# Layer 1's attention and its output stage as one stage, by pairs of neighbouring tiles of rows

### Which function is being tuned?

```python
h = _layernorm(x, axis=-1) * (1 + ca) + sa
# _L1_attn_ref: one head of 128, causal
qkv = jnp.einsum('bnd,ed->bne', h, w_qkv)
q, k, v = jnp.split(qkv, 3, axis=-1)
sim = jnp.einsum('bid,bjd->bij', q, k) * 128 ** -0.5
sim = jnp.where(causal[None], sim, -jnp.finfo(sim.dtype).max)
out = jnp.einsum('bij,bjd->bid', jax.nn.softmax(sim, axis=-1), v)
x = x + ga * (jnp.einsum('bnd,od->bno', out, w_out) + b_out)
h = _layernorm(x, axis=-1) * (1 + cb) + sb
x = x + gb * _L1_ffn_ref(h, ...)
```

### Which lines change?

`layer0_out` also stores each finished piece of `x2` to a tensor in memory, `x2_rows`. `layer1_attention` and `layer1_out` become one stage, `layer1`. The tasks are ordered by quads: two pairs of neighbouring tiles of one batch, a long pair and a short one, in turn. A pair is a unit of 256 rows. The transposed probabilities of a unit are kept side by side (in the space of `x2` and in free space of `attn`), and the product with the values takes the values as weights and 256 columns of probabilities moving, which gives the output already turned. The unit is projected, and its residual rows are loaded from `x2_rows` (a ring of 6) with the bias added on GpSimd instead of by a matmul; the scaling by the softmax's sum moves into the sum with the residual on VectorE. The rest of a unit's output work is put on the engines' queues 1 to 6 tasks behind the unit's second task. The exponential of a task is one instruction, with one sum. The additions of the offset row and the whole gain are on GpSimd.

Removed lines are left out where they are the body of `layer1_attention` or `layer1_out` above.

```diff
--- before.py
+++ after.py
+            for n in range(NB):
+                for b in range(B):
+                    sp.wait_ge(x2_made, 2 * n + b + 1)
+                    sp.dma_start(x2_rows[b].rearrange("(k c n) d -> c k n d", c=P, n=NB)[:, :, n, :], x2[:, n, b, :, :]).then_inc(x2_out, 16)
...
-def layer1_attention(nc, sems, keep, aoT, v1):
-    ident, h1T, w1T, tri = keep
+def layer1(nc, sems, keep, x2_rows, x2_out, out):
+    ident, h1T, w1T, tri, rowmod, woT, last_rows, pT_long, pT_short, v1 = keep
...
+        QUADS = [(0, 0), (0, 1), (1, 0), (1, 1), (0, 2), (0, 3), (1, 2), (1, 3)]
+        TASKS = [(b, t) for b, i in QUADS for t in (NT - 1 - 2 * i, 2 * i, NT - 2 - 2 * i, 2 * i + 1)]
+        N = len(TASKS)
+        chunks = [-(-(t + 1) // TB) for _, t in TASKS]
+        before = [sum(chunks[:u]) for u in range(N + 1)]
+        UNITS_1 = [tuple(sorted((4 * q + s, 4 * q + s + 2), key=lambda u: TASKS[u][1])) for q in range(len(QUADS)) for s in range(2)]
+        NU = len(UNITS_1)
+        X_RING = 6
+        H_RING = 4
...
+        UPFRONT = len(FILLS)
+        LATER = {u: range(UPFRONT + 2 * u, UPFRONT + 2 * u + 2) for u in range((len(FILLS) - UPFRONT) // 2)}
+        SLOTS = N + 6
         TURNS = []
+        for u in range(N):
+            TURNS += [("keys", before[u] + g) for g in range(chunks[u])] + [("fill", f) for f in LATER.get(u, ())]
...
+        def unit_of(u):
+            return 2 * (u // 4) + u % 2
+        def second_task(r):
+            return 4 * (r // 2) + r % 2 + 2
+        def due(v, lag):
+            return [r for r in range(NU) if second_task(r) + lag == v]
+        def pT(r):
+            return (pT_long, pT_short)[r % 2][:, (r // 2) % 2, :, :]
...
+        @block.sync
+        def _(sp):
+            def rows(r, mem):
+                b, t = TASKS[UNITS_1[r][0]]
+                return mem[b, P * t:P * (t + 2), :].rearrange("(k p) d -> p k d", p=P)
+            def load(r):
+                if r >= X_RING:
+                    sp.wait_ge(stored[r % X_RING], 16 * (r // X_RING))
+                sp.dma_start(xr[:, r % X_RING, :, :], rows(r, x2_rows)).then_inc(xr_in[r % X_RING], 16)
+            sp.wait_ge(x2_out, 16 * B * KV)
+            for r in range(X_RING - 1):
+                load(r)
+            for r in range(NU):
+                sp.wait_ge(res_made, r + 1)
+                sp.dma_start(rows(r, out), xr[:, r % X_RING, :, :]).then_inc(stored[r % X_RING], 16)
+                if r + X_RING - 1 < NU:
+                    load(r + X_RING - 1)
+            for n in range(X_RING):
+                sp.wait_ge(stored[n], 16 * len(range(n, NU, X_RING)))
...
+            def multiply(r):
+                low, high = UNITS_1[r]
+                b, t = TASKS[low]
+                pe.wait_ge(taken, before[max(low, high) + 1])
+                if r:
+                    pe.wait_ge(x3_made, 2 * r)
+                for kt in range(t + 1):
+                    pe.matmul(out_bank[:, 0:2 * P], v1[:, b, kt, :], pT(r)[:, kt, :], start=kt == 0, stop=False)
+                pe.matmul(out_bank[:, P:2 * P], v1[:, b, t + 1, :], pT(r)[:, t + 1, P:2 * P], start=False, stop=True) \
+                    .then_inc(multiplied, 1)
+            def project(r):
+                b = TASKS[UNITS_1[r][0]][0]
+                pe.wait_ge(ao_taken, r + 1)
+                for k in range(2):
+                    ins = pe.matmul(out_bank[:, D * k:D * (k + 1)], aoT[:, r % 2, P * k:P * (k + 1)], woT[:, b, :], start=True, stop=True)
+                ins.then_inc(projected, 1)
             score(0)
             score(1)
+            for u in range(SLOTS):
+                if u < N:
+                    turn(u, 0)
+                    if u + 2 < N:
+                        score(u + 2)
+                    if chunks[u] > 1:
+                        turn(u, 1)
+                for r in due(u, 2):
+                    project(r)
+                if u < N:
+                    for g in range(2, chunks[u]):
+                        turn(u, g)
+                for r in due(u, 1):
+                    multiply(r)
+                for n in LATER.get(u, ()):
+                    wait_for_bank(("fill", n))
+                    fill(n, bank_of(("fill", n))[:, :])
...
+                dve.tensor_reduce(mx[:, u:u + 1], scores[:, 0:w], AX.X, ALU.max).then_inc(maxed, 1)
                 dve.wait_ge(maxed, u + 1)
+                dve.tensor_scalar(nm[:, u:u + 1], mx[:, u:u + 1], -(INNER ** -0.5), None, ALU.mult).then_inc(negated, 1)
+            def moments(which, r, src, made, count):
+                dve.wait_ge(made, count)
+                for k in range(2):
+                    dve.bn_stats(st[:, which, r % 2, k, :], src[:, k, :]).then_inc(ln_stats[which], 1)
+                dve.wait_ge(ln_stats[which], 2 * r + 2)
+                if r >= 2:
+                    dve.wait_ge(shift_made[which], r - 1)
+                for k in range(2):
+                    dve.bn_aggr(mv[:, which, r % 2, k, :], st[:, which, r % 2, k, :]).then_inc(ln_done[which], 1)
+            def add_attention(r):
+                dve.wait_ge(exped, max(UNITS_1[r]) + 1)
+                dve.reciprocal(rl[:, r, :], ls[:, r, :]).then_inc(inverted, 1)
+                dve.wait_ge(inverted, r + 1)
+                dve.wait_ge(xb_made, r + 1)
+                dve.wait_ge(projected, r + 1)
+                for k in range(2):
+                    dve.scalar_tensor_tensor(out=xr[:, r % X_RING, k, :], in0=out_bank[:, D * k:D * (k + 1)], scalar=rl[:, r, k:k + 1],
+                                             in1=xr[:, r % X_RING, k, :], op0=ALU.mult, op1=ALU.add).then_inc(x3_made, 1)
+                moments(0, r, xr[:, r % X_RING, :, :], x3_made, 2 * r + 2)
+            def add_shift(r):
+                h = hr[:, r % H_RING, :, :]
+                b = TASKS[UNITS_1[r][0]][0]
+                dve.wait_ge(hs_made, r + 1)
+                dve.tensor_tensor(h, h, rowmod[:, 3, b, :].unsqueeze(1).broadcast_to([P, 2, D]), ALU.add).then_inc(h2_made, 1)
+                moments(1, r, h, h2_made, r + 1)
+            def add_branch(r):
+                dve.wait_ge(yg_made, r + 1)
+                dve.wait_ge(x3b_made, r + 1)
+                dve.tensor_tensor(xr[:, r % X_RING, :, :], xr[:, r % X_RING, :, :], hr[:, r % H_RING, :, :], ALU.add) \
+                    .then_inc(res_made, 1)
             maximum(0)
             maximum(1)
+            for u in range(SLOTS):
                 if u + 2 < N:
                     maximum(u + 2)
+                for r in due(u, 2):
+                    add_attention(r)
+                for r in due(u, 4):
+                    add_shift(r)
+                for r in due(u, 6):
+                    add_branch(r)
...
+            def exponential(u):
+                r, w = unit_of(u), P * (TASKS[u][1] + 1)
+                k = UNITS_1[r].index(u)
+                act.wait_ge(negated, u + 1)
+                if u >= 2:
+                    act.wait_ge(turned, before[u - 1])
+                act.activation(p1[:, u % 2, 0:w], region(u)[:, 0:w], ACT.Exp, bias=nm[:, u:u + 1], scale=INNER ** -0.5,
+                               accum_out=ls[:, r, k:k + 1]).then_inc(exped, 1)
+            def take(u, g):
+                n, w, r = before[u] + g, width(u, g), unit_of(u)
+                k = UNITS_1[r].index(u)
                 act.wait_ge(turned, n + 1)
...
+                if r >= 4:
+                    act.wait_ge(multiplied, r - 3)
+                act.activation(pT(r)[:, TB * g:TB * g + w // P, P * k:P * (k + 1)],
+                               bank_of(("keys", n))[:, 0:w].rearrange("p (j q) -> p j q", q=P), ACT.Copy).then_inc(taken, 1)
+            def take_ao(r):
+                act.wait_ge(multiplied, r + 1)
+                if r >= 2:
+                    act.wait_ge(projected, r - 1)
+                act.activation(aoT[:, r % 2, :], out_bank[:, 0:2 * P], ACT.Copy).then_inc(ao_taken, 1)
+            def centre(which, r, dst, src, done):
+                act.wait_ge(shift_made[which], r + 1)
                 for k in range(2):
+                    ins = act.activation(dst[:, k, :], src[:, k, :], ACT.Identity, bias=shift[:, which, r % 2, k:k + 1],
+                                         scale=rs[:, which, r % 2, k:k + 1])
                 ins.then_inc(done, 1)
+            exponential(0)
+            act.wait_ge(x2_out, 16 * B * KV)
+            for u in range(SLOTS):
+                if u < N:
+                    take(u, 0)
+                if u + 1 < N:
+                    exponential(u + 1)
+                for r in due(u, 3):
+                    if r >= H_RING:
+                        act.wait_ge(res_made, r - H_RING + 1)
+                    centre(0, r, hr[:, r % H_RING, :, :], xr[:, r % X_RING, :, :], hn_made)
+                for r in due(u, 5):
+                    centre(1, r, hr[:, r % H_RING, :, :], hr[:, r % H_RING, :, :], yn_made)
+                if u < N:
+                    for g in range(1, chunks[u]):
```

(221 more changed lines are left out.)

113 lines of the change are left out of this document (14 added, 99 removed).

### Where does the old version spend its time?

One profiled execution on the slowest core, in us unless ns is written; L12 is line 12 of the kernel. 1 busy time (PEld: TensorE's weight loads), 2 busy tenths in 40 slices (PEclk: granted clock), 3 DMA queues, 4 the chain that ended last, 5 costly groups with the idle time before them and its releaser, 6 DMA issues. The chain is left out here.

```text
span 2282.1 us, 45663 instructions
## 1 busy us (share of the span) xinstructions
PE 2114.3 (93%) x16684; PEld 927.0 (41%) x16684; DVE 1758.6 (77%) x4030; ACT 1551.3 (68%) x3249; POOL 654.6 (29%) x1219
## 2 busy tenths in 40 slices
PE   6799999999999999999999999999999698989983
PEld 5143333333333333333333333333332287567731
DVE  3888888888888888888888888888885277244477
ACT  2078787877878787878787787878787445146633
POOL 2214142332313232414233231313211044000077
PEclk8599999999999999999999999999999799999955
DMA  5230312222121303031222212130200300000001
GB/s 150 41 63 11 67 25 52 38 39 50 27 50 32 65 12 71 10 67 24 54 38 40 50 27 50 32 64 8 45 2 2 103 0 0 1 1 2 1 28 46
DMA packets 129528, 84.74 MB, mean 37 GB/s; under 512 B 90273, under 2 KB 119073, under 8 KB 129313
## 3 DMA queue, kind: packets, MB, share of 16 engines
q1 hardware_dynamic: 129312, 81.91, 18.2%
HBM read 26.81 MB, written 16.78 MB: 19 GB/s over the span
## 5 line engine op out<-in xcount | busy, mean ns | idle before, releaser
L755 ACT ACTIVATE probs<-b_bank 128x512 f32<-128x512 f32 (+1 forms) x2304 | 1171.8, 578 | 347.2 <-PE b_bank L915 336.1
L632 DVE TENSOR_REDUCE m_part<-a_bank 128x1 f32<-128x512 f32 (+3 forms) x2048 | 1190.5, 634 | 153.1 <-PE a_bank L885 111.0
L915 PE MATMUL b_bank<-q_pack,k_pack 34*128 34x512 bf16 (+7 forms) x5120 | 920.8, 348 | 4.4 <-DMA q_pack<-m_rows 2.9
L885 PE MATMUL a_bank<-k_pack,q_pack 64*128 64x512 bf16 (+3 forms) x2560 | 811.1, 357 | 54.3 <-DVE m_part L632 30.7
L957 PE MATMUL acc<-probs,v_tile 128*32 128x512 f32 (+3 forms) x5120 | 586.7, 539 | 3.1 <-POOL probs L498 0.8
L915 PEld LDWEIGHTS b_bank<-q_pack,k_pack 34*128 34x128 bf16 (+1 forms) x5120 | 310.6, 94 | 511.9 <-ACT probs L755 436.3
L885 PEld LDWEIGHTS a_bank<-k_pack,q_pack 64*128 64x128 bf16 x2560 | 226.0, 94 | 343.7 <-DVE m_part L632 209.7
L498 POOL TENSOR_SCALAR_AFFINE_SELECT probs<-probs 128x512 f32<-128x512 f32 (+1 forms) x192 | 151.7, 790 | 609.7 <-ACT probs L755 609.6
L629 DVE CUSTOM_DVE_ANT_0 a_bank<-a_bank,mask_a 128x128 f32<-128x128 f32 (+3 forms) x512 | 241.8, 512 | 66.7 <-PE a_bank L885 66.7
L957 PEld LDWEIGHTS acc<-probs,v_tile 128*32 128x32 f32 x5120 | 107.8, 108 | 174.8 <-issue 117.8
L895 PE MATMUL a_bank<-future,pick 64*128 64x128 bf16 x1024 | 134.4, 219 | 0.0
(11 more groups left out here) (199 smaller groups left out, 1869.9 us busy)
## 6 DMA issues: line engine op xcount, KB each, us to landing
q_pack<-part SPq DMA_DIRECT2D x384, 64.0 KB, 2.3
k_pack<-part SPq DMA_DIRECT2D x192, 64.0 KB, 2.3
headT<-scratch SPq DMA_DIRECT2D x80, 128.0 KB, 4.0
scratch<-qkvT SPq DMA_DIRECT2D x16, 512.0 KB, 2.8
xg<-in_L_attn_x SPq DMA_DIRECT2D x16, 256.0 KB, 2.8
scratch<-qkvT SPq DMA_DIRECT2D x32, 128.0 KB, 2.7
q_pack<-m_rows SPq DMA_DIRECT2D x256, 2.0 KB
x<-in_L_attn_x SPq DMA_DIRECT2D x4, 1024.0 KB, 11.6
```

The lines of the kernel that those rows point to most:

```text
L632: dve.tensor_reduce(out, bank[:, 0:w], AX.X, ALU.max).then_inc(a_maxed, 1)
L755: act.activation(probs[:, n % P_RING, h, at:C], b_bank[bank_no(("B", n, h))][:, at:C], ACT.Exp, scale=HD ** -0.5) \
L885: ins = pe.matmul(a_bank[at % A_RING][:, 0:w], q_pack[buf][rows, hp, 0, q:q + P], k_pack[buf][rows, 0, C * c:C * c + w], start=True, stop= ...
L915: ins = pe.matmul(b_bank[bank_no(slot)][:, at:at + C - q], k_pack[par][rows, n2, P * kt:P * (kt + 1)], q_pack[par][rows, h // 2, n2, C * j ...
```

### What were the times without the change?

| | |
|---|---|
| time, median of 3 runs | 2284.77 us (2280.68 to 2285.26) |
| the profiled execution's own time | 2283.89 us, span 2282.1 us |
| PE busy in the span | 2114.3 us (93%) |
| DVE busy | 1758.6 us (77%) |
| ACT busy | 1551.3 us (68%) |
| POOL busy | 654.6 us (29%) |

### What happened to the run time?

Change in run time: -2.3%.

The changed kernel took 2232.42 us (median of 4 runs, 2229.49 to 2235.07), the kernel before 2284.61 us beside it: ratio 0.9774, 95% interval 0.9759 to 0.979, so 52 us or 2.3% faster. The forecast was 2209 us in a range of 2180 to 2250 us.

The account below looks back on a forecast made before the run. TensorE was taken to set the merged stage's pace: start at 1993 us + 170 us of work + 20 us of waits + 24 us of tail = 2207 us, plus 2 us of time over the span, giving 2209 us, range 2180 to 2250 us.

Parts of the forecast that it names:

- overlap: Layer 1's tasks (171 us, TensorE-bound) and output stage (118 us, GpSimd and VectorE busy): the second kind of work goes under the first.
- what limits the stage: Merged layer 1 stage: TensorE still sets the pace with about 170 us, against VectorE about 123 and ScalarE about 115 us.
- GpSimd's work: Merged stage: GpSimd's 86.7 us plus 40 more large operations at 1.43 us, 144 us in all.
- the transfers of the residual: Merged stage: the residual's store and reloads are off the path, as transfers are nearly idle there.
- values as weights save nearly nothing: Values products on TensorE: about 0.46 us for 256 columns against 0.26 us for 128, half as many, saving a few us.
- the tail: Behind the last product: one unit's chain of two layernorms, gain and store, some 24 us.
- the waits between the engines: Merged stage: waits across four in-order engines (one output bank, scores ahead by two tasks) cost some 20 us.
- TensorE's own work: Merged stage: values products save a few us, last turns about 4 us, projection adds 15 us, leaving about 170 us.
- The forecast's rival: Merged stage: waits of GpSimd's small operations halve TensorE's clock, most of 170 us doubles, about 2330 us; chance of slower 0.04.

### Why was the prediction right, and where it was short?

**Main cause, as forecast: overlap.** Before the change the tasks took 171 us with GpSimd idle, and the output stage 118 us with TensorE at about half its clock. The merged stage took 240 us and the kernel 2232.4 us, 52 us less than before. With the same instructions, but all output work behind the last task, the kernel took 2323.2 us: the overlap is worth 91 us. That pays for the rest of the change, which by itself costs time: the tasks alone grew from 171 to 179 us and the output work alone from 118 to 150 us, and -90 + 8 + 32 = -50 us from the stages' lengths, near the measured -52.

**Right: what limits the stage.** The forecast said that TensorE would set the pace, that GpSimd's work would grow to some 144 us but fit under it, and that the transfers of the residual would not count. TensorE was busy for 179 of 220 us, more than any other engine. GpSimd had 126 us (its large operations took 1.27 to 1.34 us where 1.43 was used, and its small ones 49 us in all where they had taken 57), and of all waits only one of 3.9 us was for a residual load.

**Right in size: values as weights save nearly nothing.** The forecast said a few us. Its own prices (0.26 and 0.46 us a product, each with the modelled end of a group in it) would give 8 us for 128 products of 256 columns and 16 of 128 in place of 272 of 128 columns, but its sum left 1.5 us (160.5 - 4 + 15 = 171.5, taken as 170). The 1.5 us are nearer. In the kernel before, eight instructions (four products) began at 2102.03 us, and the next group at

```profile
2102.92 0.60 PE L1422 MATMUL turn_bank<-ident,p 128*128 128x128 f32 x4
```

so a product of 128 columns takes 0.22 us from start to start, and one of 256 takes 0.43 us. That makes 60 us before and 59 us after. No run has this part of the change alone; with the output work set apart, TensorE was busy for 158 us in the tasks, and for 160.5 us before the change.

**Right: the tail.** 24 us were forecast behind the last product, 21 us were measured (2212.4 to 2233.3).

**Mis-sized: the waits between the engines.** The sum had 20 us for TensorE's waits. TensorE was idle for 41 of 220 us. The trace names 39 us: 18.2 for copies of probabilities that ScalarE could not make while it stood at a centring for GpSimd's shift, 12.3 for the output bank, held until VectorE had finished a maximum of another task, and 8.9 for exponentials. Runs confirm the first two. With the centrings put behind the copies the kernel took 2220.1 us, and 2219.3 us with no wait for GpSimd's deviation at all; with the projection and the sum with the residual ahead of the next scores and maximum it took 2217.0 us; with both orders 2211.9 us, 20.5 us less than the changed kernel by the medians and 18 us by the ratios. The median had missed the forecast by 23 us. Most of this gain is queue order and not work: TensorE was busy for 176.5 us of 197 in that kernel, idle for 20.5 us as the sum had it, and busy for 178.7 of 220 in the changed one. Term by term, the profiled execution of the changed kernel lay 26 us above the sum: 21 us more waits and 9 us more work of TensorE, 3 to 4 us less tail. The third wait did not yield to smaller pieces: with the exponential in pieces of 512 keys the kernel took 2239.2 us, 6.8 us more, as ScalarE got 22 us more work.

**Mis-sized by less: TensorE's own work.** The forecast had 170 us, and TensorE was busy for 178.7 us. The granted clock (the share of 2.4 GHz) was 0.94 in the merged stage and 0.98 in the tasks before, so more of it ran at 1.2 GHz. Two equal score products (4 instructions of 512 columns) in the chain of waits show the difference:

```profile
2119.91 2.99 PE score_banks L1470 x4
...
2137.61 1.73 PE score_banks L1470 x4
```

The slow one came after a stretch in which TensorE had stood idle for 2.82 us, waiting for a copy (columns of the last three lines: stretch, us, then PE, PEld, DVE, ACT and POOL busy, PEclk, DMA share, GB/s):

```profile
2118.82 1.09 PE L1491 MATMUL turn_bank<-ident,p 128*128 128x128 f32 x4 [2.82 <-ACT x L1624]
...
2115.00:2120.00 5.00, 2.18 (x14) 1.90 (x12) 4.71 (x11) 2.01 (x5) 4.50 (x7) 0.81 0.34 105
2120.00:2125.00 5.00, 5.00 (x11) 2.89 (x11) 2.00 (x4) 3.21 (x6) 4.84 (x7) 0.51 0.00 0
2125.00:2130.00 5.00, 5.00 (x27) 4.30 (x26) 1.54 (x5) 0.77 (x2) 2.46 (x5) 1.00 0.00 0
```

After 2.2 busy us of 5, TensorE had half its clock for most of the next 5 us, although it was busy then, and the full clock again in the 5 us behind. The Trainium skill, "TensorE: Matmul & The Clock Gate", Part 1, says that the low rate is the gate's default and activity releases it; the trace agrees in these rows. The forecast's rival, that most of the stage would fall to half the clock, did not come true: such stretches were short. So a wait cost more than its own length. When ScalarE did not wait for GpSimd's deviation, and nothing in TensorE's queue was changed, TensorE was idle for 10 us less and also busy for 4 us less, at a granted clock of 0.96; with the centrings behind the copies its busy time was 173.8 us, as short. An estimate from the means, if TensorE was busy at the low clock throughout: (1 - 0.94) x 220 - (1 - 0.98) x 171 = 10 us more than in the tasks before. The two kernels show about 4 of the 8.7 us; no run took the clock alone, so how much of the rest is the clock's stays open.

**Also open:** which part of the change makes the tasks alone 8 us longer. The trace of the kernel with the output work set apart says where the time is: TensorE waited 13.1 us for exponentials, against 8.5 us before the change, and 6.4 us for copies of probabilities, against none, while its busy time was 2 us less. The whole-unit products, the new order of the tasks and the single exponential came together; of these only the last was undone, and only in the merged stage, where that made the kernel slower.

### What carries over to other kernels?

Two stages in a row that are limited by different engines can be worth merging even where the merged form has more work: here 90 us of overlap paid for 40 us of extra length. In each slot of a queue, put first the work that the limiting engine waits for, be it a copy that it reads or the step that frees a bank it needs, and behind it the work that itself waits for a slower helper engine: two such changes of order were worth about 20 us together. Alone they gave 12 and 15 us, so such gains overlap; measure them together.

### What did the runs show of the hardware?

Some of VectorE's sums of two tiles in SBUF got longer when GpSimd worked at the same time. The sum with the branch took 0.66 us in the median and up to 1.70 us:

```profile
L1584 DVE TENSOR_TENSOR xr<-xr,hr x16: 656/659/1695, 2060.4 to 2229.5; 128x512 f32<-128x512 f32 x16
```

The longest started 0.12 us behind a product of GpSimd (start, us, engine):

```profile
2064.82 1.27 POOL L1697 TENSOR_TENSOR hr<-hr,rowmod 128x512 f32<-128x512 f32 x1 [2.48 <-ACT hr L1638]
2064.94 1.70 DVE L1584 TENSOR_TENSOR xr<-xr,hr 128x512 f32<-128x512 f32 x1
```

The product ends at 2066.09 us and the sum at 2066.64 us. That looks as if it had begun when GpSimd was done, and not as if both had shared a rate. The Trainium skill, "SBUF — State Buffer", Who interferes with whom, says that a VectorE instruction with two SBUF inputs contends with a GpSimd instruction that reads SBUF, and that the pair of ports they share is an exclusive lock. The trace agrees here (1.70 us = 1.15 + 0.55, near the wait and one undisturbed sum of 0.66), and again where VectorE adds the offset row, 0.68 us when undisturbed:

```profile
2069.08 1.27 POOL L1697 TENSOR_TENSOR hr<-hr,rowmod 128x512 f32<-128x512 f32 x1
...
2069.99 0.91 DVE L1577 TENSOR_TENSOR hr<-hr,rowmod 128x512 f32<-128x512 f32 x1
```

GpSimd's product ends at 2070.35 us, and 0.91 us = 0.36 + 0.55 again. GpSimd's small operation behind the product in the first case took 0.65 us in place of 0.19, while VectorE's sum ran. The small operation (0.65 us, from 2066.04 us) is the first step of the deviation for which the centring at 2067.91 us waits.
